# A gated cross-attention block: an output tile added before the rotation's sum, the cosine product kept in PSUM, and the turns reordered at the boundaries

**Trace summary.** One profiled execution on the slowest core, in us unless ns is written; L12 is line 12 of the kernel. 1 busy time (PEld: TensorE's weight loads), 2 busy tenths in 40 slices (PEclk: granted clock), 3 DMA queues, 4 the chain that ended last, 5 costly groups with the idle time before them and its releaser, 6 DMA issues.

```text
span 1276.1 us, 21692 instructions
## 1 busy us (share of the span) xinstructions
PE 1222.3 (96%) x7984; PEld 999.2 (78%) x7984; DVE 911.0 (71%) x1330; ACT 484.0 (38%) x767; POOL 503.7 (39%) x277
## 2 busy tenths in 40 slices
PE   4799999999999999989999999999999999998998
PEld 3578888888888888877878888888888888876876
DVE  6687867767676767787677767676867677885663
ACT  4343434343444434344343334343434343431110
POOL 4263534434443424375353524353535344520000
PEclk8899999999999999989999999999999999998999
DMA  7210110101010101122110101010101111100001
GB/s 252 114 63 21 34 50 33 49 33 49 31 52 16 62 3 66 34 73 89 38 51 17 51 16 66 16 66 16 50 32 33 49 33 49 43 17 17 33 34 50
DMA packets 19355, 60.69 MB, mean 48 GB/s; under 512 B 2545, under 2 KB 2673, under 8 KB 19185
## 3 DMA queue, kind: packets, MB, share of 16 engines
q1 hardware_dynamic: 18080, 57.43, 13.1%
q0 software_dynamic: 768, 2.10, 0.5%
q10 hardware_dynamic: 464, 0.60, 0.1%
HBM read 55.92 MB, written 4.19 MB: 47 GB/s over the span
## 4 chain that ended last, share of the span: by engine, by line
PE 87%; DVE 5%; issue 3%; POOL 2%; ACT 1%; DMA 0%; DVEq 0%; ACTq 0%
PE proj_ps L1012 15%; PE proj_ps L1014 14%; PE proj_ps L1013 14%; PE y_ps L1012 10%; PE y_ps L1014 10%; PE y_ps L1013 10%; PE soft_ps L1192 5%; PE attn_ps L1255 5%; PE soft_ps L1234 2%; POOL swapped L418 1%; PE soft_ps L1087 1%; DVE q_rot L763 1%; PE attn_ps L1025 1%; DVE resid L775 1%; DVE stats L696 1%
## 5 line engine op out<-in xcount | busy, mean ns | idle before, releaser
L418 POOL TENSOR_TENSOR swapped<-swapped,sin_t 128x512 f32<-128x512 f32 x160 | 269.6, 1685 | 605.6 <-ACT swapped L550 598.2
L763 DVE TENSOR_TENSOR q_rot<-straight,swapped 128x512 f32<-128x512 f32 x128 | 206.7, 1615 | 45.1 <-DVE straight L747 32.2
L1012 PE MATMUL y_ps<-wo_hi,o_hi 128*128 128x512 f32 x512 | 204.2, 399 | 14.1 <-DVE resid L775 8.3
L1012 PE MATMUL proj_ps<-x_hi,wq_hi 128*128 128x512 f32 x512 | 212.9, 416 | 1.2 <-ACT sin_t L531 1.2
L1014 PE MATMUL proj_ps<-x_hi,wq_lo 128*128 128x512 f32 x512 | 202.8, 396 | 0.0
L1013 PE MATMUL proj_ps<-x_lo,wq_hi 128*128 128x512 f32 x512 | 201.6, 394 | 0.0
L1013 PE MATMUL y_ps<-wo_lo,o_hi 128*128 128x512 f32 x512 | 201.0, 393 | 0.0
L1014 PE MATMUL y_ps<-wo_hi,o_lo 128*128 128x512 f32 x512 | 200.8, 392 | 0.0
L631 ACT CAST o_hi<-attn_ps 128x512 fp32r<-128x512 f32 x128 | 68.8, 589 | 303.1 <-PE attn_ps L1255 303.1
L775 DVE SCALAR_TENSOR_TENSOR resid<-y_ps,gate_gain,resid 128x512 f32<-128x512 f32 x128 | 95.5, 746 | 108.8 <-PE y_ps L1014 108.4
L549 ACT COPY swapped<-proj_ps 64x512 f32<-64x512 f32 x160 | 93.5, 584 | 128.1 <-PE proj_ps L1014 81.8
(11 more groups left out here) (127 smaller groups left out, 1918.3 us busy)
## 6 DMA issues: line engine op xcount, KB each, us to landing
raw<-wq_dram SPq DMA_DIRECT2D x32, 512.0 KB, 3.3
raw<-wo_dram SPq DMA_DIRECT2D x32, 512.0 KB, 3.5
raw<-wkv_dram SPq DMA_DIRECT2D x15, 512.0 KB, 3.2
out_dram<-q_rot SPq DMA_DIRECT2D x16, 256.0 KB, 2.0
raw<-ctx_t_dram SPq DMA_DIRECT2D x6, 512.0 KB, 4.3
resid<-x_dram SPq DMA_DIRECT2D x4, 512.0 KB, 9.0
resid<-x_dram SPq DMA_DIRECT2D x1, 2048.0 KB, 9.7
raw<-a_t_dram SPq DMA_DIRECT2D x2, 512.0 KB, 3.7
```

The lines of the kernel that those rows point to most:

```text
L418: nc.gpsimd.tensor_tensor(swapped[:, u % 2, :], swapped[:, u % 2, :], sin_t[:, g * GROUP:(g + 1) * GROUP], ALU.mult).then_inc(sin_done, 1)
L763: nc.vector.tensor_tensor(dst, straight[:, r % 2, :], swapped[:, u % 2, :], ALU.add).then_inc(rope_done, 1)
L1012: nc.tensor.matmul(ps, l_hi, r_hi, start=begin and i == 0, stop=False)
```

**Timings so far.**

| what | before |
|---|---|
| profiled execution, its own time | 1277.89 us |
| its span | 1276.1 us |
| TensorE busy | 1222.3 us (96%) |
| VectorE busy | 911.0 us (71%) |
| ScalarE busy | 484.0 us (38%) |
| GpSimd busy | 503.7 us (39%) |
| rotation's sum on VectorE (L763), both operands in SBUF | x128, mean 1615 ns |
| cosine product on VectorE (L747), one operand in PSUM | x160, mean 680 ns |
| output added on VectorE (L775), one operand in PSUM | x128, mean 746 ns |
| sine product on GpSimd (L418) | x160, mean 1685 ns |

**Reference program.**

```python
# x, ctx: 32 x 64 x 512; 32 query heads in 8 groups, D = 128; 64 experts of rank 8, top 16
def attn(query, key, value, position_ids, Wq, Wk, Wv, Wo):
    q = heads(query @ Wq); k = heads(key @ Wk); v = heads(value @ Wv)
    q = q * cos + _rotate_half(q) * sin
    k = k * cos + _rotate_half(k) * sin
    scores = einsum('bhqd,bhkd->bhqk', q, k) / sqrt(D)
    attn = softmax(where(mask == 0, -1e9, scores))
    return einsum('bhqk,bhkd->bhqd', attn, v).transpose(0, 2, 1, 3).reshape(...) @ Wo

def ffn(x, A_w, B_w, Wq_w, keys):
    scores = (x @ Wq_w.T) @ keys.T
    gate = one_hot_weights(softmax(top_k(scores, 16)))
    z = x @ A_w.T
    return ((z.reshape(..., 64, 8) * gate[..., None]).reshape(..., 512) @ B_w.T) * 2

x = x + tanh(g_xattn[0]) * attn(_layernorm(x), ctx, ctx, ...)
x = x + tanh(g_ffn[0]) * ffn(_layernorm(x), ...)
```

**Patch.**

1. VectorE writes the cosine product back into the projection's PSUM bank; the sum reads it there. TensorE's projections wait for the sum (`rope_done`) before they reuse a bank, not for the product (`cos_done`).
2. VectorE adds output tile 0 between product and sum of a tick's first rotated projection.
3. In the two ticks that turn the tables for the second half, TensorE turns them after the first output tiles, and turns the tokens between output tiles 2 and 3; ScalarE's and VectorE's lists follow. GpSimd waits for the second table in tick 1, not before the iteration.
4. At the end of attention VectorE makes the low parts of the outputs before the gates' softmax; two statistics move into the feed-forward loop; TensorE makes bottleneck tile 1 after the last attention, turns bottleneck tile 0 before output tile 3, and waits for the last additions at the expansions. The last but one expansion is split around the last turn.

```diff
             def times_cos(name, it, opening=False):
                 u, r, g = place(name, opening)
                 dve.wait_ge(swap_done, it * ROT + (r + 1))
-                if not (opening and r < 1):
-                    dve.wait_ge(rope_done, it * ROT + r - 1 if r else it * ROT - 1)
-                nc.vector.tensor_tensor(straight[:, r % 2, :], proj_ps[u % BANKS][:, :],
+                nc.vector.tensor_tensor(proj_ps[u % BANKS][:, :], proj_ps[u % BANKS][:, :],
                                         cos_t[:, g * GROUP:(g + 1) * GROUP], ALU.mult).then_inc(cos_done, 1)
...
-                nc.vector.tensor_tensor(dst, straight[:, r % 2, :], swapped[:, u % 2, :], ALU.add).then_inc(rope_done, 1)
+                nc.vector.tensor_tensor(dst, proj_ps[u % BANKS][:, :], swapped[:, u % 2, :], ALU.add).then_inc(rope_done, 1)
...
                     if not last:
                         times_cos(units[0], owner)
-                        add_rotated(units[0], owner)
                     if outputs:
                         add_output(done_half, done_it, done_g, 0)
                     if not last:
+                        add_rotated(units[0], owner)
                         times_cos(units[1], owner)
...
                     if last:
                         gates_top(0)
-                        group_stats(6)
-                        moments(6)
-                        gates_softmax(0)
-                        gate_bottleneck(0)
...
             outputs_lo(NIT - 1, TICKS - 1)
+            gates_softmax(0)
+            gate_bottleneck(0)
             add_output(1, NIT - 1, 1, 0)
...
@@ TensorE
-                    pe.wait_ge(cos_done, (it - back) * ROT + r + 1)
+                    pe.wait_ge(rope_done, (it - back) * ROT + r + 1)
...
-                    if closing and s == 2 and not ending:
-                        pe.wait_ge(o_lo_ready, n * 2)
-                        pe.wait_ge(x_lo_ready, 2 * h * GT + 2)
-                        turn_trig(h, 0)
-                    if first and half == 1 and s == 0:
-                        pe.wait_ge(o_lo_ready, n * 2)
-                        pe.wait_ge(x_lo_ready, 3 * GT + 2)
-                        turn_trig(1, 1)
...
+                    if tables is not None:
+                        pe.wait_ge(o_lo_ready, n * 2)
+                        pe.wait_ge(x_lo_ready, turning[0] * GT + turning[1])
+                        turn_trig(1, tables)
+                    elif turning:
                         turn_tile(turning[0], turning[1], None if start else n)
                         turn_tile(turning[0], turning[1] + 1, None if start else n)
...
                     if outputs:
                         project_output(done_it, done_g, 2, [0, 1], True)
+                        if tables is not None:
+                            pe.wait_ge(trig_ready, (GROUPS + tables + 1) * 2)
+                            turn_tile(turning[0], turning[1], n)
+                            turn_tile(turning[0], turning[1] + 1, n)
                         project_output(done_it, done_g, 3, [0, 1], True)
                     if pair == 1:
-                        if last:
-                            bottleneck(1)
-                        else:
+                        if not last:
                             make(units[3], s)
...
             end = NIT * TICKS
+            bottleneck(1)
             project_output(NIT - 1, 1, 0, [1], True)
             project_output(NIT - 1, 1, 1, [1], True)
             turn_tile(5, 2, end)
             turn_tile(5, 3, end)
             project_output(NIT - 1, 1, 2, [0, 1], True)
+            pe.wait_ge(probs_copied, end)
+            turn_bottleneck(0)
             project_output(NIT - 1, 1, 3, [0, 1], True)
-            pe.wait_ge(probs_copied, end)
-            pe.wait_ge(y_added, NIT * TILES)
...
-                expand(i)
+                if i == FFN_TILES - 2:
+                    expand(i, range(0, 2))
+                    turn_bottleneck(i + 1)
+                    expand(i, range(2, EC))
+                else:
+                    expand(i)
```

More of the change, by code:

```diff
@@ L427, in iteration @@
                     owner = it + 1 if s == 3 else it
+                    if moments_of == HALVES and s == 1:
+                        pool.wait_ge(trig_ready, 8)
                     if units:
@@ L477, in _ @@
                 if half == 1:
-                    pool.wait_ge(trig_ready, 8)
+                    pool.wait_ge(trig_ready, 6)
                 iteration(half * KVH, moments_of=half + 1)
@@ L590, in iteration @@
                         wq_part(1, it + 2)
-                    if closing and s == 2 and not ending:
-                        fill_tables(h, 0)
-                    if first and half == 1 and s == 0:
-                        fill_tables(1, 1)
                     if not last:
                         swap(units[1], owner)
+                    tables = None
+                    if closing and s == 2 and not ending:
+                        tables = 0
+                    if first and half == 1 and s == 0:
+                        tables = 1
+                    if tables is not None:
+                        fill_tables(1, tables)
                     if s == 1:
@@ L608, in iteration @@
                         swap(units[2], owner)
+                    turning = None
                     if closing and s >= 1:
-                        j, t = 2 * h + s // 3, 2 if s == 2 else 0
-                        turned_hi(j, t)
-                        turned_hi(j, t + 1)
+                        turning = 2 * h + s // 3, 2 if s == 2 else 0
                     if first and s == 0:
-                        turned_hi(2 * half + 1, 2)
-                        turned_hi(2 * half + 1, 3)
+                        turning = 2 * half + 1, 2
+                    if turning and tables is None:
+                        turned_hi(turning[0], turning[1])
+                        turned_hi(turning[0], turning[1] + 1)
                     act.wait_ge(probs_turned, tick0 + (s + 1))
@@ L893, in iteration @@
                         add_rotated(units[1], owner)
-                    if turning:
+                    tables = closing and s == 2 and not ending or first and half == 1 and s == 0
+                    if turning and not tables:
                         token_lo(turning[0], turning[1])
@@ L901, in iteration @@
                         add_output(done_half, done_it, done_g, 2)
+                        if tables:
+                            token_lo(turning[0], turning[1])
+                            token_lo(turning[0], turning[1] + 1)
                         add_output(done_half, done_it, done_g, 3)
@@ L983, in _ @@
                 more = k + 1 < FFN_GROUPS
-                bottleneck_lo(i)
+                if i + 1 < FFN_TILES:
+                    bottleneck_lo(i)
                 if r == 3 and k + 2 < FFN_GROUPS:
@@ L1002, in _ @@
                 if i == 0:
+                    group_stats(6)
+                if i == 1:
+                    moments(6)
+                if i == 4:
                     group_stats(7)
-                if i == 1:
+                if i == 5:
                     moments(7)
+                if i == FFN_TILES - 2:
+                    bottleneck_lo(i + 1)
                 finish(i)
@@ L1113, in route_group @@
                     pe.wait_ge(router_lo_ready, 1)
-                    pe.wait_ge(cos_done, NIT * ROT)
+                    pe.wait_ge(rope_done, NIT * ROT)
                 else:
@@ L1149, in turn_bottleneck, with expand @@
                 last.then_inc(z_turned, 1)
-            def expand(i):
+            def expand(i, chunks=range(EC)):
                 pe.wait_ge(z_hi_ready, i + 1)
@@ L1155, in expand @@
                     pe.wait_ge(final_done, i - 1)
-                three_products(y_ps[i % 2][:, :], [
+                else:
+                    pe.wait_ge(y_added, NIT * TILES - 1 + i)
+                whole = chunks[-1] == EC - 1
+                done = three_products(y_ps[i % 2][:, :], [
                     (o_hi[:, i % 2, 0, c * P:(c + 1) * P], o_lo[:, i % 2, 0, c * P:(c + 1) * P],
-                     b_hi[:, c, :], b_lo[:, c, :]) for c in range(EC)]).then_inc(ffn_done, 1)
+                     b_hi[:, c, :], b_lo[:, c, :]) for c in chunks], begin=chunks[0] == 0, end=whole)
+                if whole:
+                    done.then_inc(ffn_done, 1)
             def iteration(half, it, first=False, closing=False):
@@ L1295, in _ @@
                     group_logits(k + 1)
-                turn_bottleneck(i)
+                if 0 < i < FFN_TILES - 1:
+                    turn_bottleneck(i)
                 if 0 < i < FFN_TILES - 1:
```

**Effect.** Change in run time: -2.6%.

| | before | after |
|---|---|---|
| median of the timed executions | 1277.63 us (4) | 1243.75 us (4: 1243.58 to 1244.03) |
| ratio, 95% interval | | 0.9739 (0.9722 to 0.9756) |
| span of the profiled execution | 1276.1 us | 1242.0 us |
| TensorE busy | 1222.3 us (96%) | 1212.8 us (98%) |
| VectorE busy | 911.0 us | 755.6 us |

What follows compares the result with a forecast made beforehand. TensorE, busy 96% of the span, was taken to bound the kernel. Gains of 6 + 5.5 + 2.8 + 1.4 + 4.5 = 20.2 us, less 2 held back, gave 1278 - 18 = 1260 us, 8 times in 10 between 1251 and 1271.

Steps and rivals of the forecast that it cites:

- The waits for output additions: Output projection: 14 TensorE waits for VectorE's additions, 8.3 us; some 6 us back, since tile 0 is added before the rotation's sum.
- The tables' turn: Turn of the rotation's tables: TensorE waited 2.8 us for its operand; coming two projections later returns 2.8 us.
- The clock: Lower TensorE clock after waits, 0.96 over 80 us and 0.94 over 60 us: about two thirds return, 4.5 us.
- The low parts at the end: End of attention: TensorE waited 5.8 us for outputs' low parts behind statistics and softmax; moving those behind returns about 5.5 us.
- the last expansion: The last expansion waited 1.4 us, which splitting it hides: 1.4 us.
- The bank: Loop's projections: bank released with the sum, shortened to about 0.7 us from PSUM, done before the bank is wanted.
- The forecast's way to a slower kernel: Sum not shortened; 32 four-projection ticks each wait 0.4 to 1.3 us for a bank: 1302 us; slower given 0.07.
- 2 us held back for waits that turn up elsewhere: Whole kernel: 2 us taken off the 20.2 us of gains for waits appearing in other places.
- VectorE is relieved too, off the path: VectorE, with the shorter sum: relieved, but off the path, so given no gain of its own.

Runs made afterwards that it cites:

- run 26: Not a label: 26 counts ticks. That run: kernel before, projections waiting for the sum before reusing a bank, sum still in SBUF; 1288.06 us.

**Why the prediction was wrong.**

I forecast 1260 us, between 1251 and 1271; measured were 1243.75 us. The direction held, and so did the mechanisms but one: VectorE, taken to be off the path, was on it around the boundary. The terms add up to 20.2 us, 14 us short of the 34 in span: about 6 us too little for the waits for output additions, 4 for the clock, 3.4 for a wait without a term, and 1 at the end of attention.

The main cause of the gain is that VectorE's sum of the rotation no longer reads two SBUF tiles while GpSimd works. With one operand in PSUM its mean fell from 1615 to 690 ns, and that alone, without the other three parts, took the kernel from 1276.1 to 1256.9 us of span, 19.2 of the 34.1 us. Most of the rest is the reordered end, 10.5 us alone in its profiled execution and 9.2 in the median. That leaves 4.4 us (34.1 - 19.2 - 10.5) for the boundary's order, a subtraction and not a run; the boundary's order alone gained 5.9 us in its profiled execution and 3.2 us in the median. Adding the output tile first alone gained 13.7 us, but on ground that it shares with the PSUM operand: with the other three parts in place the PSUM operand was worth 5.7 us more.

Step by step:

- **The waits for output additions, put at 6 us: mis-sized.** The row said 8.3 us in 14 waits. The lengths of the ticks say that these delays cost 7.8 us in the 12 plain ticks of the loop, 2.1 us in the opening and 3.7 us behind the boundary, of which 1.7 are clock: 11.9 us without it. A wait that shows as 0.39 us there stretched its tick by 0.65 us: the row measures from the modelled end of four transposes, shown 0.60 us long, while in the changed kernel the next product starts 0.35 us after their start. And around the boundary the row shows only what reached TensorE as this wait, not the softmax that started 1.6 us late behind two sums of 2.8 us.
- **The tables' turn, put at 2.8 us: half of it was left out.** The row of 2.8 us was right. Next to it TensorE waited 3.4 us for the gathered rows of the first table. I took that wait, without looking at its place, for one of the opening, and gave it no term. The two ticks gave 5.65 and 4.63 us and the tick before them 0.45, of which 6.2 are the two waits and 4.4 clock.
- **The clock, put at 4.5 us: it was about 8.4 us.** I read two stretches, 0.96 over 80 us and 0.94 over 60, worth 6.8 us, and took two thirds of them. The first table's tick lay outside both, with a clock of 0.86 over 24.4 us, and cost 2.7 us; the stretch at the end of attention was worth 2.3 us and not 3.6, as TensorE stood still for 2.3 of its 6.8 us at 1.2 GHz. Four stretches had a part at 1.2 GHz (that tick, two behind it, the end of attention), in the changed kernel none, so all came back rather than two thirds. The timeline shows matmuls of 512 columns 0.43 us apart in such a stretch (604.03, 604.46, 604.88 us) and 0.23 us apart elsewhere. The Trainium skill, "TensorE: Matmul & The Clock Gate", Part 1, gives 426.7 ns from start to start for such a matmul at 1.2 GHz and 215.7 ns at 2.4 GHz; by these figures the trace agrees, closely at the lower level.
- **The low parts at the end (5.5 us) and the last expansion (1.4 us): nearly right.** From the last tick on 10.2 us were gained, 2.3 of them clock, so 7.9 against the forecast 6.9. The waits of 5.8 and 1.4 us are gone, and with them one of 0.9 us that had no term.
- **The bank: right.** No projection waits for its bank after the change. That it held because the sum got short is shown by the run that had the later release without the PSUM operand: 28 new waits and 9.8 us more. The forecast's way to a slower kernel had 32 such waits of up to 1.3 us; in that run 26 ticks grew by 0.45 to 0.53 us each.
- **2 us held back for waits that turn up elsewhere: none did.** TensorE's waits got fewer, and none is new.
- **"VectorE is relieved too, off the path": wrong, and the deepest of these.** The PSUM product alone also took 2.8 and 2.7 us off the two ticks of the tables, which I had not linked to it at all, and my own expectation of that run missed it. In the first of them VectorE was busy 18.0 us before and 13.0 us with the sum in PSUM, and the clock stayed at 1.00. Of these 5 us 3.7 are one softmax product, 4.40 us long before and 0.69 us with the sum in PSUM. Its inputs stayed in SBUF: VectorE reached it 0.25 us before a gather of GpSimd ended, and with the sum in PSUM just as the gather ended. An engine that is 71% busy on average was on the path in just the ticks where its operations were held up.

What stays open: why the boundary's order alone gave executions of two lengths, and how robust the short softmax product is. It took 0.69 us in both profiled kernels with the PSUM operand and 4.39 to 5.71 us in the six without, so the order of the boundary does not decide it; but a start 0.25 us earlier against GpSimd separates the two cases, and no run moves that start by itself.

**What to carry to other kernels.**

When an elementwise operation takes more than twice its usual time on average, look at what GpSimd does at those moments before counting it as work: here it was waiting, and one operand in PSUM ended that. Size a gain from the lengths of like ticks in one trace, slow against undisturbed (17.64 against 16.99 us), rather than from the waits' row, which showed 0.39 of the 0.65 us; and read the granted clock tick by tick, over each gap, for a gap can be paid a second time in clock. Cures for the same wait do not add up: the PSUM operand was worth 19.2 us alone and 5.7 us on top of the other parts.

**What the runs showed of the hardware that was not expected.**

- A VectorE operation with two SBUF operands can be held up over several GpSimd operations in a row: 5.71 us for one of 0.69 us elsewhere, over the end of a gather and three operations (1.31, 2.42, 1.31 us).
- The length of a wait did not tell whether the clock fell. In the kernel before, a wait of 1.86 us at 647 us stood beside a clock of 0.91 in its tick; with the PSUM product alone, waits of 2.7 and 1.7 us in the tables' ticks left it at 1.00 there.
- GpSimd gains too when VectorE's sum leaves SBUF: its sine product went from 1685 to 1475 ns with the PSUM product alone, and stayed at 1682 to 1686 ns in every run with the sum in SBUF.
